# Decoder layer on one core: v times Wo in cross-attention, from one fp32 product to three fp32r passes

## What was changed

u is made from v and Wo split into parts. ScalarE casts each 512-column piece of Wo to its high part, GpSimd subtracts for the low part, and GpSimd makes both parts of v. TensorE then runs three fp32r passes. The staging buffer of x (x_st) now lies in u, and the copied scores (sT) lie in the probabilities' buffer (p). The load of Wo waits for the splits rather than for the products.

```diff
-        x_st = sb("x1_st", [P, 2, D])
-        sT = sb("sT", [P, HB, L])
+        x_st = u[0][:, 0].bitcast(F32)
+        sT = p[:].rearrange("p b h m -> p b (h m)")
-        v = sb("xv", [P, P])
+        v = [sb(f"xv{n}", [P, P], F32R) for n in ("h", "l")]
+        wo_part = [sb(f"xwo{n}", [P, 2, BANK], F32R) for n in ("h", "l")]
...
             def load_wo(n, pair):
-                sp.wait_ge(u_summed, GL * n + CR)
+                if not isinstance(n, int) or n > 0:
+                    sp.wait_ge(wo_split, GL * n)
...
                 load_wq(XPAIRS * hf, 0)
+                if hf:
+                    for j in range(OJ):
+                        sp.wait_ge(mixed[j], HT * (XPAIRS * hf - 1))
...  # TensorE, compute_u
-                        pe.wait_ge(wo_loaded, 16 * n + 16)
+                    pe.wait_ge(wo_split, GL * n + r + 1)
                     pe.wait_ge(gu_read[r % 2], uses + r // 2 + CR)
-                    nc.tensor.matmul(gu_ps[r % 2][:], v[:], wo_raw[:, hh, j * BANK:(j + 1) * BANK], start=True, stop=True).then_inc(u_summed, 1)
+                    for i, (hv, hw) in enumerate(SPLIT3):
+                        last = nc.tensor.matmul(gu_ps[r % 2][:], v[hv][:], wo_part[hw][:, r % 2, :], start=i == 0, stop=i == 2)
+                    last.then_inc(u_summed, 1)
...  # ScalarE
+            def split_wo(n, r):
+                hh, j = divmod(r, OJ)
+                if r == 0:
+                    act.wait_ge(wo_loaded, 16 * n + 16)
+                act.wait_ge(u_summed, GL * n + r - 1 + CR)
+                nc.scalar.copy(wo_part[0][:, r % 2, :], wo_raw[:, hh, j * BANK:(j + 1) * BANK]).then_inc(wo_hi, 1)
...  # ScalarE, a step
                     for b in range(HB):
                         for i in range(OJ):
                             split_u(n, slot, OJ * b + i)
+                        if b == 0:
+                            for r in range(OJ, 2 * OJ):
+                                split_wo(n, r)
                         copy_s(n, pr, b, hf)
...
                         exponent(n, b)
+                    if not last:
+                        for r in range(OJ):
+                            split_wo(n + 1, r)
                     if not last:
                         split_g(n + 1, 0)
                         split_g(n + 1, 1)
...  # GpSimd: v in two parts, and the low part of Wo
+                nc.gpsimd.tensor_tensor(v[1][:], rows, v[0][:], ALU.subtract).then_inc(v_staged, 1)
+            def split_wo(n, r):
+                hh, j = divmod(r, OJ)
+                pool.wait_ge(wo_hi, GL * n + r + 1)
+                nc.gpsimd.tensor_tensor(wo_part[1][:, r % 2, :], wo_raw[:, hh, j * BANK:(j + 1) * BANK], wo_part[0][:, r % 2, :], ALU.subtract).then_inc(wo_split, 1)
...  # GpSimd, a step
+                    for r in range(OJ, 2 * OJ):
+                        split_wo(n, r)
                     for b in range(HB):
...  # share products of the two batches, stage_v(n + 1)
+                    if not last:
+                        for r in range(OJ):
+                            split_wo(n + 1, r)
```

More of the change, by code:

```diff
@@ L747, in cross_attend @@
         std, rstd, offset = (sb(n, [P, HT]) for n in ("std2", "rstd2", "offset2"))
-        cell, cell_p = sb("cell2", [P, HT]), sb("cell2p", [P, 1])
+        cell, cell_p = sb("cell2", [P, HT]), sb("cell2p", [P, 2])
         s_ps, t_ps, gu_ps, o_ps = pb("s_ps"), pb("t_ps"), pb("gu_ps"), pb("o_ps")
@@ L755, in cross_attend @@
         u_summed, u_hi, gu_read = sem("u_summed", 1), sem("u_hi"), two("gu_read", 1)
+        wo_hi, wo_split, v_hi = sem("wo_hi"), sem("wo_split"), sem("v_hi")
         scored, s_copied, s_turned = two("scored"), two("s_copied", 1), two("s_turned")
@@ L843, in compute_u @@
                         pe.wait_ge(v_staged, n + 1)
-                        pe.wait_ge(wo_loaded, 16 * n + 16)
-                    hh, j = divmod(r, OJ)
+                    pe.wait_ge(wo_split, GL * n + r + 1)
                     pe.wait_ge(gu_read[r % 2], uses + r // 2 + CR)
-                    nc.tensor.matmul(gu_ps[r % 2][:], v[:], wo_raw[:, hh, j * BANK:(j + 1) * BANK], start=True, stop=True).then_inc(u_summed, 1)
+                    for i, (hv, hw) in enumerate(SPLIT3):
+                        last = nc.tensor.matmul(gu_ps[r % 2][:], v[hv][:], wo_part[hw][:, r % 2, :], start=i == 0, stop=i == 2)
+                    last.then_inc(u_summed, 1)
             def score(n, uses, b, blocks):
@@ L1001, in step @@
                     split_p(n, 1)
+                for r in range(OJ):
+                    split_wo(XPAIRS * hf, r)
                 pairs(act, hf, step)
@@ L1122, in stage_v @@
                 pool.wait_ge(u_summed, GL * n + CR)
-                nc.gpsimd.tensor_tensor(cell_p[:], c.ones[:], c.ones[:], ALU.mult)
-                nc.gpsimd.tensor_tensor(v[:], kvT[:, bass.ds(kv + XKV, 1), hf * P:(hf + 1) * P].rearrange("p a m -> p (a m)"),
-                                        c.ones[:].to_broadcast([P, P]), ALU.mult).then_inc(v_staged, 1)
+                rows = kvT[:, bass.ds(kv + XKV, 1), hf * P:(hf + 1) * P].rearrange("p a m -> p (a m)")
+                nc.gpsimd.tensor_tensor(cell_p[:, 0:1], c.ones[:], c.ones[:], ALU.mult)
+                nc.gpsimd.tensor_tensor(v[0][:], rows, c.ones[:].to_broadcast([P, P]), ALU.mult).then_inc(v_hi, 1)
+                pool.wait_ge(v_hi, n + 1)
+                nc.gpsimd.tensor_tensor(cell_p[:, 1:2], c.ones[:], c.ones[:], ALU.mult)
+                nc.gpsimd.tensor_tensor(v[1][:], rows, v[0][:], ALU.subtract).then_inc(v_staged, 1)
[3 more added lines that the diff above has]
+                nc.gpsimd.tensor_tensor(wo_part[1][:, r % 2, :], wo_raw[:, hh, j * BANK:(j + 1) * BANK], wo_part[0][:, r % 2, :], ALU.subtract).then_inc(wo_split, 1)
             def normalise(hf, t):
```

## The computation

```python
x = layernorm(x + self_attention(x))                    # x: (4, 512, 1024)
# cross-attention: 32 heads of 128, 8 kv heads, 64 context rows for each batch
q = (x @ Wq + bq).reshape(B, L, NKV, G, HDIM)
k_, v_ = split(ctx @ Wkv + bkv)
attn = softmax(einsum('blkgd,bmkd->bkglm', q, k) / sqrt(128))
o = einsum('bkglm,bmkd->blkgd', attn, v).reshape(B, L, 4096)
x = layernorm(x + o @ Wo + bo)
x = layernorm(x + feed_forward(x))
```

## Where the time went without the edit

| what | us |
|---|---|
| median of 3 runs | 2648.53 |
| span of the profiled execution | 2644.9 |
| TensorE busy, whole span | 2383.8 (90%) |
| VectorE, ScalarE, GpSimd busy, whole span | 1808.7, 1086.0, 828.9 |
| TensorE busy between 1300 and 1780 (steps of the first half) | 472.56 of 480 |
| VectorE, ScalarE, GpSimd busy there | 358.50, 163.90, 58.26 |
| granted clock of TensorE there | 1.00 |

### Its profile

One profiled execution on the slowest core, in us unless ns is written; L12 is line 12 of the kernel. 1 busy time (PEld: TensorE's weight loads), 2 busy tenths in 40 slices (PEclk: granted clock), 3 DMA queues, 4 the chain that ended last, 5 costly groups with the idle time before them and its releaser, 6 DMA issues. The chain is left out here.

```text
span 2644.9 us, 40005 instructions
## 1 busy us (share of the span) xinstructions
PE 2383.8 (90%) x13090; PEld 2051.8 (78%) x13090; DVE 1808.7 (68%) x3728; ACT 1086.0 (41%) x2430; POOL 828.9 (31%) x876
## 2 busy tenths in 40 slices
PE   7999588888888888988799999998999999948998
PEld 7999477777777777877677777776777777738997
DVE  4444389999999996430477777778777777764545
ACT  2000278888888882001333333334333333323332
POOL 3333267677767775420120000002300000011111
PEclk9999789999999999999899999999999999979999
DMA  4221300000000002224411111124311111132211
GB/s 157 91 77 61 107 20 18 18 21 21 18 18 21 21 18 80 95 79 144 151 64 63 63 63 63 63 87 156 135 68 63 63 63 63 48 128 88 71 71 48
DMA packets 134041, 183.21 MB, mean 69 GB/s; under 512 B 58865, under 2 KB 100849, under 8 KB 134001
## 3 DMA queue, kind: packets, MB, share of 16 engines
q1 hardware_dynamic: 112752, 153.31, 17.7%
q10 hardware_dynamic: 21248, 29.36, 3.1%
HBM read 144.90 MB, written 37.75 MB: 69 GB/s over the span
## 5 line engine op out<-in xcount | busy, mean ns | idle before, releaser
L507 POOL TENSOR_TENSOR probs<-probs,share 128x128 f32<-128x128 f32 (+3 forms) x520 | 358.0, 720 | 206.7 <-DVE share L470 206.7
L1049 DVE TENSOR_TENSOR acc<-o_ps,acc 128x512 f32<-128x512 f32 x512 | 341.2, 687 | 111.8 <-PE o_ps L886 92.5
L1135 POOL TENSOR_TENSOR xp<-xp,xshare 128x512 f32<-128x512 f32 x64 | 66.7, 1043 | 907.8 <-DVE xshare L1038 907.8
L952 ACT CAST uh<-gu_ps 64x512 fp32r<-64x512 f32 x256 | 148.8, 581 | 389.5 <-PE gu_ps L847 386.3
L417 ACT ACTIVATE probs<-probs,shift 128x128 f32<-128x128 f32 (+3 forms) x524 | 288.7, 558 | 5.7 <-DVE shift L466 5.7
L375 PE MATMUL out_ps<-pTh,v_pad 128*128 128x256 f32 (+2 forms) x1024 | 266.5, 332 | 0.0
L856 PE MATMUL s_ps<-x1Th,gh 128*128 128x512 f32 x512 | 258.2, 504 | 1.3 <-DVE x1Tl L1055 0.7
L1024 DVE TENSOR_TENSOR ul<-gu_ps,uh 64x512 fp32r<-64x512 f32 x256 | 176.2, 688 | 99.4 <-ACT uh L952 97.5
L886 PE MATMUL o_ps<-uh,xpTh 128*128 128x512 f32 x512 | 207.2, 405 | 17.2 <-DVE acc L1049 17.2
L475 DVE TENSOR_TENSOR pTl<-tp,pTh 128x512 fp32r<-128x512 f32 (+1 forms) x258 | 200.9, 819 | 6.8 <-ACT pTh L423 2.8
L423 ACT CAST pTh<-tp 128x512 fp32r<-128x512 f32 (+1 forms) x258 | 175.9, 695 | 70.9 <-PE tp L364 65.7
(11 more groups left out here) (186 smaller groups left out, 5473.0 us busy)
## 6 DMA issues: line engine op xcount, KB each, us to landing
wq_raw<-in_wqT_dram SPq DMA_DIRECT2D x32, 1024.0 KB, 4.8
xwo_raw<-in_xa_wo_dram SPq DMA_DIRECT2D x32, 1024.0 KB, 4.8
qkv<-rows ACTq DMA_DIRECT2D x16, 768.0 KB, 3.8
x_raw<-in_xT_dram SPq DMA_DIRECT2D x16, 512.0 KB, 4.0
x_in<-in_x_dram SPq DMA_DIRECT2D x16, 512.0 KB, 3.3
x<-z ACTq DMA_DIRECT2D x16, 512.0 KB, 2.6
wkv<-in_wkv_dram SPq DMA_DIRECT2D x8, 1024.0 KB, 7.5
acc<-x SPq DMA_DIRECT2D x8, 1024.0 KB, 10.5
```

Source lines behind the costliest of these rows:

```text
L507: nc.gpsimd.tensor_tensor(s, s, share[:, j, q:q + 1].to_broadcast([P, PW[q]]), ALU.mult).then_inc(shared, 1)
L952: nc.scalar.copy(u[0][hh * XL:(hh + 1) * XL, slot, b, j * BANK:(j + 1) * BANK], gu_ps[r % 2][b * XL:(b + 1) * XL, :]).then_inc(u_hi, 1)
L1049: nc.vector.tensor_tensor(a, o_ps[j][:], a, ALU.add).then_inc(added[j], 1)
L1135: nc.gpsimd.tensor_tensor(p[:, b], p[:, b], share[:, b].unsqueeze(2).to_broadcast([P, TPB * 2, XL]), ALU.mult).then_inc(shared[b], 1)
```

## On the chip

Change in run time: +1.4%.

The changed kernel takes 2684.65 us (median of 4 runs, 2683.68 to 2687.07) against 2648.91 us before, measured with it. It is slower by some 36 us: the ratio is 1.0137, 95% interval 1.0123 to 1.0152.

The account below looks back on a forecast made before the run. The prediction took TensorE's matmul stream to bound cross-attention. From 2648.5 us it took 22 for cheaper products and added 13 and 32 for cast stalls and 2 for the later x load: 2674 us, range 2654 to 2690.

Parts of the forecast that it names:

- the engines other than TensorE mostly idle: Cross-attention, 1300 to 1780 us: TensorE busy 472 of 480 us, the other engines mostly idle there.
- First place: ScalarE, two casts between the second piece of u and the scores' copy: TensorE stalls about 0.4 us, 32 times, 13 us.
- Second place: ScalarE, two casts between the second exponential and g's first split: step's end moves by 1.06 us, 30 times, 32 us.
- The saving of the passes: Products of v and Wo: three fp32r passes cost 0.69 us against 0.86, saving 0.17 each, 128 times, 22 us.
- GpSimd has room: Cross-attention: GpSimd can take the two added 128x512 subtractions per batch; no cost was counted for them.
- The shared staging buffer: Change of halves: the staged x shares a buffer with u, so its load starts later, about 2 us, once.

## Review

### Why the prediction was right, and what it missed

The forecast was slower, 2674 us with a range of 2654 to 2690; measured were 2684.65 us. The direction and the two places it named hold; one loss was missing, one saving was too small, and one of the waits ended at another instruction than it said. It also called the engines other than TensorE mostly idle: ScalarE and GpSimd were (163.90 and 58.26 busy us of 480), but VectorE was busy for 358.50, or 75%.

- **Main cause of the measured outcome.** ScalarE's casts of Wo, put ahead of work that TensorE waits for, cost 0.52 + 1.03 us in every ordinary step of 32.30 us (there are 32 steps, of two heads each); with both pairs moved to where ScalarE is idle, the same work done, the kernel took 2646.93 us instead of 2684.65. That is the larger part. The second cause is GpSimd's low parts of Wo, queued behind 18.8 us of bias additions in the second step of each half: with that block cut and nothing moved, the changed kernel took 2667.76 us. With both done it took 2622.61 us, 22.7 less than the kernel before with the block cut.
- **First place** (two casts ahead of the copy of the scores, forecast a stall of 0.4 us, 13 us in all): right and slightly small. With these casts moved alone an ordinary step became 0.52 us shorter. The forecast took 1.06 us for the two casts, from casts that read PSUM; those of Wo took 1.14. The kernel gained only 9.5 us, mainly because in the first step of the second half the moved casts stand behind a square root for whose input ScalarE waits 5.44 us, and TensorE waits 6.17 us for what comes of them.
- **Second place** (two casts ahead of the first split of g, forecast 1.06 us a step): right in size and in its start: VectorE already waited there for that split, so the casts' 1.06 us lengthened its wait by 1.04. The forecast then followed the chain over the sum, the share and GpSimd's product to the last turn of the probabilities. TensorE's wait for that turn did not grow (0.31 us before, 0.29 after). The stall came sooner, at the third product for g, which needs the PSUM bank that VectorE has just read: 30.2 us in 30 steps, where the kernel before waited there once. With these casts moved alone, 1.03 us came back in each ordinary step and the wait fell to 1.3 us in all.
- **The saving of the passes** (forecast 0.17 us a product, 0.69 a step, 22 us in all): right in kind, too small. With both pairs of casts moved an ordinary step is 31.66 - 30.75 = 0.91 us shorter than before. A product with the pass behind it fell from 1.09 to 0.90 us, 0.76 us a step; most of the rest fits the passes that follow: behind the plain fp32 product score passes came every 0.231 us, behind the fp32r one every 0.227. The weight loads' idle time with no named cause fell from 22.0 to 0.8 us in 350 us of steps (the first row below is of the kernel before, the second of the changed one, with us in total, times and the longest); that it is the reason is not shown. The Trainium skill, FP8 and Floating Point Precision, section TensorE Precision Notes, gives true FP32 as four passes; by this trace a product took 0.86 us, 3.7 times a pass of 0.23, which agrees roughly.

```profile
PEld s_ps L856 <- issue: 22.0, 93, 0.2
```
```profile
PEld s_ps L863 <- issue: 0.8, 5, 0.2
```

- **"GpSimd has room"**: this is the step that failed. It was read from a mean of 58 busy us in 480. In the second step of each half GpSimd runs eight bias additions in one block. Before, only the product with the share stood behind it, which is due late in a step (cutting the block gave 2.5 us); now the low parts for the third of the step's four u products do, which are due in its middle (cutting it gave 16.9 us, and 24.3 with the casts moved). TensorE waited 6.55 us there in the first half, and its clock fell. The diff of GpSimd's step, read beside the call that adds the bias ahead of the loop, would have shown it.
- **The shared staging buffer** (forecast 2 us once): near in size, cause not shown. The two steps around the change of halves grew by 1.9 us together, where two ordinary ones grew by 1.3, and TensorE waited twice, 1.5 us in all, for the load of the staged x; no run gave x its own buffer back.
- **The sum.** As an estimate from the measured sizes: about -28 for the passes (0.91 us in some 31 steps), +16 and +31 for the two places, +17 for the bias queue, +2 for the change of halves, which makes +38, against 37.6 between the two spans and 35.7 between the medians. Such a sum is rough, as the costs do not simply add (the bias queue was 17 or 24 us by where the casts stood). Without the queue it would be about +21. The forecast of +25 had a saving some 6 us too low and a loss of some 17 us missing, and these two partly offset; that it came within 11 us of the measured time is in part luck.

### What to carry to other kernels

When work is moved to an engine that is idle on the mean, look at what stands directly behind it in that engine's order, and at every step that is not an ordinary one: first, second, last, change of stage. Where the next engine already waits ("idle 1.17, released by ScalarE"), expect added work to pass through in full: here 1.06 us of casts made that wait 1.04 us longer. Then look for the first instruction that needs the late result, not the last one of the chain. The same four casts cost 37.7 us less when two stood behind the copy rather than ahead of it, and two in the idle time at the end of the step.

### What the runs showed of the hardware

- Around a wait of 6.55 us TensorE's granted clock fell: 1.00 from 1330 to 1335.40, 0.78 as the mean of the wait, 0.50 between 1341.94 and 1345.93 with passes every 0.43 us against 0.23, thus the lower of its two levels (1.2 GHz), and 1.00 (2.4 GHz) from then on. The nine passes between 1341.94 and 1345.93 took 3.99 us where nine at 0.23 take 2.07, so by this estimate the fall added about 1.9 us to the wait itself. The waits of 5.53 us (second half) and, with the first pair of casts moved, of 6.17 us were followed by the same 0.43 us.
- At 2.4 GHz, score passes behind the plain fp32 product came every 0.231 us (seven distances in 1.62 us), behind the fp32r one every 0.227 (seven in 1.59). The profile gives no cause for the gap in the weight loads; no run separated it.
- GpSimd's subtraction of two full 128x512 operands took 1.29 us, its product of one such operand with a repeated smaller one (128x8) 1.04 us.
